# A graph network stack on 8 cores: second layer's scores from more columns of its node product and column transposes, and two masks moved from TensorE to VectorE

### What does this kernel compute?

```python
def _gat(inp, adj_mask, W, a):          # layer 0, twice; the second time with adj
    h = inp @ W
    f1, f2 = h @ a[:F_, 0], h @ a[F_:, 0]
    e = leaky_relu(f1[:, :, None] + f2[:, None, :], 0.2)
    if adj_mask is not None: e = where(adj_mask > 0, e, -9e15)
    return elu(softmax(e) @ h)

def _L1(x, adj, W, a):                  # layer 1
    Wh = einsum('bnf,hfd->bhnd', x, W)
    ei, ej = einsum('bhnd,hd->bhn', Wh, a1), einsum('bhnd,hd->bhn', Wh, a2)
    e = leaky_relu(ei[:, :, :, None] + ej[:, :, None, :], 0.2)
    e = where(adj > 0, e, -9e15)
    return elu(softmax(e) @ Wh)

def _L3(inp, adj, W1, W2, W3):          # layer 3
    e = leaky_relu((inp @ W1) @ (inp @ W2).T, 0.2)
    e = where(adj > 0, e, -1e12)
    return relu(softmax(e) @ (inp @ W3))
```

### What was edited?

Layer 1's folded weights (eight columns, high and low part) now stand behind the 256 columns of its node weights. Its node product is made graph by graph over 264 columns, in a bank each; ScalarE copies the last eight to the unit's statistics. The target terms are spread by four column transposes a graph, as in layer 0, and the source term is the bias of the leaky relu, one head at a time. The product of terms, the row tiles and the steps that wrote them are gone. In the second attention of layer 0 and in layer 3 VectorE adds the mask while it reads the scores from the bank, and the leaky relu then works in place; TensorE's mask products are gone. The tables of banks and pages and the lists of all engines are new.

```diff
-        l1_w, q_w, k_w, v_w, o_w = (split(n, FC, F) for n in ("l1_w", "q_w", "k_w", "v_w", "o_w"))
+        l1_w = split("l1_w", FC, F + 2 * HEADS)
+        q_w, k_w, v_w, o_w = (split(n, FC, F) for n in ("q_w", "k_w", "v_w", "o_w"))
...
-        fah_w = sb("fah_w", [P, FC, P], f32r)
+        fah_w = l1_w[0][:, :, F:F + 2 * HEADS], l1_w[1][:, :, F:F + 2 * HEADS]
...
-        ident_bf = sb("ident_bf", [P, P], bf16)
...
-        row0, row1 = sb("row0", [P, 1]), sb("row1", [P, 1])
-        head0, head1 = sb("head0", [P, HEADS]), sb("head1", [P, HEADS])
-        neg_lo = sb("neg_lo", [P, 1])
-        row0_s, head1_s = sb("row0_s", [P, 1]), sb("head1_s", [P, HEADS])
...
-        stat = [sb(f"stat{u}", [P, 48]) for u in range(UNITS)]
+        stat = [sb(f"stat{u}", [P, 64]) for u in range(UNITS)]
...
+        def b_f(u, g):
+            return small(u, 48 + 2 * HEADS * g, 2 * HEADS)
+
+        def b_src(u, g, h):
+            return b_f(u, g)[:, 2 * h:2 * h + 1]
+
+        def b_dst(u, g, h):
+            return b_f(u, g)[:, 2 * h + 1:2 * h + 2]
...
-                  {"1x": 1, "1f": 1, "1h": 1, "1s": 2, "1p": 2, "1v": 1, "1y": 1, "2x": 1, "2q": 1, "2k": 1, "2h": 1, "2s": 2, "2p": 2, "2v": 1, "2y": 1,
+                  {"1x": 1, "1h": 2, "1s": 2, "1p": 2, "1v": 1, "1y": 1, "2x": 1, "2q": 1, "2k": 1, "2h": 1, "2s": 2, "2p": 2, "2v": 1, "2y": 1,
...
-                def project_terms(psum, w, src, chunks):
-
-                    for c in range(chunks):
-                        nc.tensor.matmul(psum[:, 0:T], w[:, c, :], src[0][:, c, :], start=c == 0, stop=False)
-                        last = nc.tensor.matmul(psum[:, 0:T], w[:, c, :], src[1][:, c, :], start=False, stop=c == chunks - 1)
-                    return last
...
-                    score_rows(u, claim("s1", u), True).then_inc(J["s1"].full, 1)
+                    score_rows(u, claim("s1", u)).then_inc(J["s1"].full, 1)
...
-                    if u == 0:
-                        pe.wait_ge(consts_ready, 2)
-                    psum = claim("s2", u)
-                    nc.tensor.matmul(pairs(psum[:, 0:T]), ident_bf[:, :], mask_gt[:, :].unsqueeze(1).to_broadcast([P, G, N]), start=True, stop=False)
-                    score_rows(u, psum, False).then_inc(J["s2"].full, 1)
+                    score_rows(u, claim("s2", u)).then_inc(J["s2"].full, 1)
...
-                def f_l1(u):
+                def n_l1(u, g):
                     pe.wait_ge(*taken("1x", u))
+                    need_split(u, "w_l1", FC - 1)
                     need_fold(u, "fah")
-                    psum = claim("1f", u)
-                    project_terms(psum, fah_w, halves("bin1", u), FC).then_inc(J["1f"].full, 1)
+                    psum = claim("1h", u, g)
+                    project_nodes(psum, l1_w, halves("bin1", u), FC, (g,), F + 2 * HEADS).then_inc(J["1h"].full, 1)
 
                 def nodes(u, l):
                     pe.wait_ge(*taken(f"{l}x", u))
-                    need_split(u, ("w_l1", "w_v")[l - 1], FC - 1)
+                    need_split(u, "w_v", FC - 1)
                     psum = claim(f"{l}h", u)
-                    project_nodes(psum, (l1_w, v_w)[l - 1], halves(f"bin{l}", u), FC, range(G), F).then_inc(J[f"{l}h"].full, 1)
+                    project_nodes(psum, v_w, halves(f"bin{l}", u), FC, range(G), F).then_inc(J[f"{l}h"].full, 1)
 
                 def s_l1(u, g):
-                    pe.wait_ge(S["rows_ready"], at(u, 1, 0))
+
+                    pe.wait_ge(S["f_ready"], at(u, G, g))
                     psum = claim("1s", u, g)
-                    nc.tensor.matmul(psum[:, :], tile("bf", u)[:, g * N:(g + 1) * N], b_rows(u)[:, g, :], start=True, stop=True).then_inc(J["1s"].full, 1)
+                    for h in range(HEADS):
+                        last = nc.tensor.matmul(psum[:, h * N:(h + 1) * N], b_dst(u, g, h).to_broadcast([P, P]), ident[:, :], is_transpose=True,
+                                                start=h == 0, stop=h == HEADS - 1)
+                    last.then_inc(J["1s"].full, 1)
...
                     psum = claim("3s", u)
-                    nc.tensor.matmul(pairs(psum[:, 0:T]), ident_bf[:, :], mask_gt[:, :].unsqueeze(1).to_broadcast([P, G, N]), start=True, stop=False)
                     for g in range(G):
                         r = slice(g * N, (g + 1) * N)
                         for c in range(FC):
-                            last = nc.tensor.matmul(psum[:, r], cols(tile("cg", u), FC)[:, c, r], cols(tile("cw", u), FC)[:, c, r], start=False, stop=(g, c) == (G - 1, FC - 1))
+                            last = nc.tensor.matmul(psum[:, r], cols(tile("cg", u), FC)[:, c, r], cols(tile("cw", u), FC)[:, c, r], start=(g, c) == (0, 0), stop=(g, c) == (G - 1, FC - 1))
...
                 def lrelu(u, which):
-                    name = ("s1", "s2")[which]
-                    act.wait_ge(*full(name, u))
+                    if which == 0:
+                        act.wait_ge(*full("s1", u))
+                    else:
+                        act.wait_ge(*taken("s2", u))
                     for g in range(G):
                         r = slice(g * N, (g + 1) * N)
-                        last = nc.scalar.activation(z_a(u, which)[:, r], bank(name, u)[:, r], ACT.Prelu, bias=a_src(u)[:, g:g + 1], alpha=SLOPE)
-                    last.then_inc(J[name].taken, 1)
+                        src = bank("s1", u) if which == 0 else z_a(u, 1)
+                        last = nc.scalar.activation(z_a(u, which)[:, r], src[:, r], ACT.Prelu, bias=a_src(u)[:, g:g + 1], alpha=SLOPE)
+                    last.then_inc(J["s1"].taken if which == 0 else S["a2_lrelu"], 1)
...
-                def f_hi(u):
-                    act.wait_ge(*full("1f", u))
-                    room(act, "bf", u)
-                    nc.scalar.activation(tile("bf", u)[:, 0:T], bank("1f", u)[:, 0:T], ACT.Copy).then_inc(S["f_hi"], 1)
-
-                def rows_l1(u):
-                    act.wait_ge(*taken("1f", u))
-                    nc.scalar.activation(pairs(tile("bf", u)[:, 0:T]), bX(u), ACT.Identity, bias=row1[:, :], scale=row0_s[:, :])
-                    for h in (0, 1):
-                        last = nc.scalar.activation(b_rows(u)[:, :, h * N:(h + 1) * N], bX(u), ACT.Identity,
-                                                    bias=head0[:, h:h + 1], scale=head1_s[:, h:h + 1])
-                    last.then_inc(S["rows_act"], 1)
-
-                def copy_nodes(u):
-                    act.wait_ge(*full("1h", u))
-                    room(act, "wh", u)
-                    if u == 0:
+                def f_l1(u, g):
+
+                    act.wait_ge(*full("1h", u, g))
+                    nc.scalar.activation(b_f(u, g), bank("1h", u, g)[:, F:F + 2 * HEADS], ACT.Copy).then_inc(S["f_ready"], 1)
+
+                def copy_nodes(u, g):
+                    act.wait_ge(S["f_ready"], at(u, G, g))
+                    if g == 0:
+                        room(act, "wh", u)
+                    if (u, g) == (0, 0):
                         act.wait_ge(ident_ready, 2)
-                    nc.scalar.activation(tile("wh", u), bank("1h", u)[:, :], ACT.Identity, bias=plus1[:, :]).then_inc(J["1h"].taken, 1)
+                    nc.scalar.activation(tile("wh", u)[:, g * F:(g + 1) * F], bank("1h", u, g)[:, 0:F], ACT.Identity, bias=plus1[:, :]).then_inc(J["1h"].taken, 1)
 
                 def b_lrelu(u, g):
                     act.wait_ge(*taken("1s", u, g))
-                    nc.scalar.activation(tile("bz1", u, g), tile("bz1", u, g), ACT.Prelu, alpha=SLOPE).then_inc(S["b1_lrelu"], 1)
+                    for h in range(HEADS):
+                        z = tile("bz1", u, g)[:, h * N:(h + 1) * N]
+                        last = nc.scalar.activation(z, z, ACT.Prelu, bias=b_src(u, g, h), alpha=SLOPE)
+                    last.then_inc(S["b1_lrelu"], 1)
...
-                    act.wait_ge(*full("3s", u))
-                    room(act, "zc", u)
-                    nc.scalar.activation(tile("zc", u)[:, 0:T], bank("3s", u)[:, 0:T], ACT.Prelu, alpha=SLOPE).then_inc(J["3s"].taken, 1)
+                    act.wait_ge(*taken("3s", u))
+                    nc.scalar.activation(tile("zc", u)[:, 0:T], tile("zc", u)[:, 0:T], ACT.Prelu, alpha=SLOPE).then_inc(S["c_lrelu"], 1)
...
-                def zero_folds(u):
-                    link(nc.vector.memset(adj_01, 0.0))
-                    for c in range(FC):
-                        last = nc.vector.tensor_copy(fah_w[:, c, :], adj_01)
-                    link(last)
...
+                def mask_a(u):
+                    dve.wait_ge(*full("s2", u))
+                    nc.vector.tensor_tensor(pairs(z_a(u, 1)), pairs(bank("s2", u)[:, 0:T]), mask_gt[:, :].unsqueeze(1).to_broadcast([P, G, N]),
+                                            ALU.add).then_inc(J["s2"].taken, 1)
+
                 def less_max(u, which):
-                    dve.wait_ge(*taken(("s1", "s2")[which], u))
+                    if which == 0:
```

(138 more changed lines are left out.)

219 lines of the change are left out of this document (69 added, 150 removed), and 154 rows, old and new, of tables (BANK_JOBS, PAGE_TILES, names).

### Where does the old version spend its time?

One profiled execution on the slowest core, in us unless ns is written; L12 is line 12 of the kernel. 1 busy time (PEld: TensorE's weight loads), 2 busy tenths in 40 slices (PEclk: granted clock), 3 DMA queues, 4 the chain that ended last, 5 costly groups with the idle time before them and its releaser, 6 DMA issues.

```text
span 315.8 us, 7624 instructions; the slowest of 8 cores (314.3 to 315.8 us)
## 1 busy us (share of the span) xinstructions
PE 308.2 (98%) x2534; PEld 286.8 (91%) x2534; DVE 274.9 (87%) x759; ACT 268.1 (85%) x776; POOL 103.6 (33%) x145
## 2 busy tenths in 40 slices
PE   7889999999999999999999999999999999999996
PEld 7778988899898999998899899998999999899995
DVE  5589899999999999899998999999989988577745
ACT  3565878899999999898999899999998979957752
POOL 2132031120221043133357143525524417562250
PEclk9999999999999999999999999999999999999999
DMA  7988000000000000000000000000000000000014
GB/s 178 244 276 306 8 0 0 3 0 2 1 2 1 2 3 0 2 2 2 1 2 3 0 1 2 2 1 3 2 0 2 1 3 2 33 2 4 0 68 166
DMA packets 5654, 10.53 MB, mean 33 GB/s; under 512 B 752, under 2 KB 1136, under 8 KB 5616
## 3 DMA queue, kind: packets, MB, share of 16 engines
q1 hardware_dynamic: 5616, 10.04, 10.4%
HBM read 7.94 MB, written 2.10 MB: 32 GB/s over the span
## 4 chain that ended last, share of the span: by engine, by line
PE 89%; DMA 3%; ACT 2%; SPq 1%; DVE 1%; issue 1%; POOL 0%; POOLq 0%; DVEq 0%; ACTq 0%
PE bank L407 19%; PE bank L409 18%; PE bank L408 18%; PE bank L418 12%; PE bank L525 5%; DMA x<-in_x 3%; PE bank L605 3%; PE bank L560 2%; PE bank L630 2%; PE bank L643 2%; PE bank L680 2%; PE bank L695 1%; ACT page L850 1%; PE bank L590 1%; PE bank L504 1%; SPq L351 1%
## 5 line engine op out<-in xcount | busy, mean ns | idle before, releaser
L1353 POOL TENSOR_TENSOR page<-page,stat 128x512 f32<-128x512 f32 x30 | 32.4, 1080 | 71.0 <-DVE stat L1176 39.2
L418 PE MATMUL bank<-ident,page 128*128 128x128 f32 x368 | 52.6, 275 | 1.3 <-DVE page L1033 1.1
L850 ACT ACTIVATE page<-page,stat 128x128 f32<-128x128 f32 x128 | 49.8, 403 | 2.3 <-DVE stat L1171 2.3
L418 PEld LDWEIGHTS bank<-ident,page 128*128 128x128 f32 x368 | 41.7, 141 | 4.9 <-DVE page L1033 1.6
L407 PE MATMUL bank<-page_f32r,mlp_w_hi 128*128 128x256 f32 x128 | 37.4, 292 | 0.1
L409 PE MATMUL bank<-page_f32r,mlp_w_lo 128*128 128x256 f32 x128 | 35.7, 279 | 0.0
L408 PE MATMUL bank<-page_f32r,mlp_w_hi 128*128 128x256 f32 x128 | 35.7, 279 | 0.0
L1033 DVE TENSOR_SCALAR page<-x,stat 128x256 f32<-128x256 f32 x64 | 23.9, 416 | 6.6 <-POOL stat L1328 6.6
L1326 POOL TENSOR_TENSOR stat<-stat,eps_t 128x2 f32<-128x2 f32 x32 | 10.5, 328 | 54.6 <-DVE stat L1028 54.6
L407 PE MATMUL bank<-fc_w_hi,page_f32r 128*128 128x512 f32 x64 | 26.4, 413 | 1.1 <-DVE page_f32r L1055 1.1
L1343 POOL TENSOR_TENSOR page<-page,stat 128x256 f32<-128x256 f32 x16 | 9.9, 619 | 51.5 <-DVE stat L1084 51.5
(11 more groups left out here) (206 smaller groups left out, 1072.4 us busy)
## 6 DMA issues: line engine op xcount, KB each, us to landing
x<-in_x SPq DMA_DIRECT2D x8, 256.0 KB, 10.8
out<-x SPq DMA_DIRECT2D x7, 256.0 KB, 2.1
page<-in_w_mlp SPq DMA_DIRECT2D x4, 256.0 KB, 7.4
page<-in_w_fc SPq DMA_DIRECT2D x4, 256.0 KB, 7.1
fc_a<-in_a_fc SPq DMA_DIRECT2D x1, 512.0 KB, 9.8
rows<-in_rows SPq DMA_DIRECT2D x1, 512.0 KB, 12.8
page<-in_w_hand SPq DMA_DIRECT2D x1, 256.0 KB, 10.7
page<-in_w_l1T SPq DMA_DIRECT2D x1, 256.0 KB, 12.5
```

The costliest lines, as they stand in the source:

```text
L418: last = nc.tensor.transpose(psum[:, i * P:(i + 1) * P], s, ident[:, :])
L850: last = nc.scalar.activation(z[:, h * N:(h + 1) * N], z[:, h * N:(h + 1) * N], ACT.Exp, bias=row_max(u)[:, g * HEADS + h:g * HEADS + h + ...
L1353: nc.gpsimd.tensor_tensor(z, z, spread(row_inv(u)[:, g * HEADS:(g + 1) * HEADS]), ALU.mult).then_inc(S[f"b{l}_norm"], 1)
```

### What were the times without the change?

| | before |
|---|---|
| median of 3 runs (lowest to highest) | 317.44 us (316.66 to 319.08) |
| profiled execution, its own time / span of its slowest core | 317.62 / 315.8 us |
| PE / DVE / ACT / POOL busy | 98% / 87% / 85% / 33% |
| 60 to 220 us: PE busy of each 40 us | 39.96, 40.00, 40.00, 40.00 |
| the same, DVE | 37.99, 37.17, 37.91, 38.00 |
| the same, ACT | 38.54, 38.20, 37.65, 38.14 |
| 290 to 316 us: PE / DVE / ACT busy | 22.70 / 15.04 / 14.34 us |
| chain that ended last: PE | 89% |
| PE mask products (L551, L676) | x16, 128x256 bf16 |
| PE row product (L590) | x16, 128x512, mean 456 ns |
| PE products of 128x512 in a run (L408) | mean 395 ns |
| DVE passes that make the rows (L1140, L1145, L1151) | x8 each, 478, 406, 409 ns |
| DVE reduction of 128x256 (L1080) | x16, 411 ns |
| ACT steps that make the rows (L824, L828, L830) | 3.1, 4.9, 8.7 us in all |

### What happened to the run time?

Run time went up by 0.88%.

| | before | after |
|---|---|---|
| median of 7 runs (lowest to highest) | 317.12 us (316.66 to 319.08) | 320.19 us (319.99 to 320.86) |
| ratio, with its 95% interval | | 1.0088 (1.007 to 1.0105) |
| profiled execution, own time / span of its slowest core | 317.62 / 315.8 us | 320.26 / 318.4 us |
| PE / DVE / ACT busy, us | 308.2 / 274.9 / 268.1 | 310.1 / 272.2 / 268.8 |
| ACT instructions | 776 | 816 |

The account below looks back on a forecast made before the run. TensorE, busy 98% of the span, was taken as the bound, with VectorE and ScalarE at about 95%. Its net 2 to 3 us less was to come off nearly whole, giving 314.8 us, range 311.5 to 318.5.

Parts of the forecast that it names:

- TensorE's saving comes off nearly whole: Whole kernel: the likeliest end, with TensorE's 2 to 3 us less work showing almost fully in the time, 314.8 us.
- The new lists neither add nor mend much: Reordered instruction lists of all engines: claimed to cost or save little, with no size of their own.
- TensorE's own sum, 2 to 3 us less: TensorE, eight units: 3.8 and 1.9 us removed, 2.4 to 3.2 us given back, 0.3 to 0.4 us added.
- ScalarE, 0 to 4 us more: ScalarE: loses 16.7 and 9.7 us; gains 20 to 24 us of small passes, 3 to 4 of copies, about 2 of splits.
- VectorE, 3.7 us less: VectorE, each unit: loses three passes (1.29 us), gains two masks of 256 columns (about 0.41 us each).
- The way named to the other side: Heavier ScalarE and added VectorE-ScalarE hops in two attentions make TensorE wait: 320 us; slower by over 1% given 0.11.

### Why was the prediction wrong?

The forecast was 314.8 us and the kernel took 320.2 us, 0.9% more than before instead of 0.8% less.

**The main cause.** TensorE's work did get less, by 1.4 to 1.7 us, but TensorE runs one fixed list beside a ScalarE that is now busy 97% of three of the middle stretches of 40 us (38.8 to 38.9 us each; before 94 to 96%), and what it saved it lost again, and more: its waits above 20 ns rose by 1.7 to 2.0 us, the longer interval cost about as much (2.2 ns in each of some thousand products of 256 columns), and it starts 0.8 us later. Three places were tried. The largest is the leaky relu of layer 1: 64 passes of 128 columns (20.3 us) instead of 16 of 512 (9.7 us). With one pass a page (the source term left out) and nothing else changed, TensorE's stretch from its first 512-column product to its last product was 1.6 us shorter (296.21 to 294.64 us) and the kernel 1.5 us quicker; on top of the two other repairs it was 1.8 us (295.58 to 293.79 us). The second is where the tiles lie: with the pages at their old addresses the stretch was 0.9 us shorter (296.44 to 295.55 us). The third is the start: VectorE waits 2.12 us for a rounded part of the first weight, and the first 512-column product begins at 17.94 us instead of 17.12. With all three put right together the kernel took 0.999 times the time before (0.9972 to 1.0008). That is a balance and not a full account: the one pass leaves ScalarE with 259.5 us of work, 8.6 us less than before the change, and whether such a relief would have made the kernel before quicker too was not tried.

**"TensorE's saving comes off nearly whole."** This is the step that failed. TensorE was in step with the others before, with waits of 1.9 us in sum over the middle of the kernel; after the change they were 3.9 us. Even with the three repairs together, and a lighter ScalarE than before, the stretch was 293.79 us against 294.06 before: 0.3 us shorter, where the work had fallen by 1.4 to 1.7 us. So more than 1 us of the saving stayed in waits that no run assigns to a step; the new order of the lists and the added hops for the masks are both open as their cause.

**"The new lists neither add nor mend much."** They add 0.8 us at the start, by the trace: one transposition in ScalarE's list. Put right, with the old addresses, it moved the first 512-column product from 17.83 to 17.08 us and the median core's span by as much, in the timed runs too (from 317.0 to about 316.2 us); the measured time, that of the slowest core, did not fall. When the two masks were put on VectorE in the lists of before, the kernel took 329.94 us, 3.7% more, though TensorE had 1.6 to 1.8 us less to do; how much of that is the lists and how much the masks' hops, the run does not say.

**TensorE's own sum, 2 to 3 us less.** Its terms were nearly right: the four transposes take 0.44 us against 0.23 for the product they replace, the term product 3.8 us and the mask products 1.8 us went, eight columns in 96 products cost 0.35 us. The exchange in sixteen places gives back 3.3 us, so the sum is 1.9 to 2.0 us, at the lower end of what was named; pooled intervals of the trace give 1.4 to 1.7 us. What the sum lacked was a term for the interval itself. It took the interval of before for granted in all products of 256 columns, 116.3 ns in the mean, but it became 118.5 ns, since the removed constants and the wider weight had shifted the pages from 64 bytes behind a multiple of 128 to 96 bytes. In the kernel before, 32 bytes of padding alone cost 2.7 us of the stretch; in the changed kernel only 0.9 us came back when the interval did, as TensorE's waits above 20 ns grew by about 0.9 us.

**ScalarE, 0 to 4 us more.** It rose by 0.7 us (268.1 to 268.8), inside the range, though by the terms given its lower end should have been 1.4 us less, not 0. ScalarE's sum did not tell what TensorE would wait: with about the same sum before and after, TensorE's waits doubled, while ScalarE's load moved between the stretches (38.20 to 38.81 us of 40 from 100 us on, 37.65 to 35.01 from 140). Whether it is this load that counts, or that the passes lengthen the path from scores to products while the row steps that went had stood ahead of the scores, no run separates. The sizes were right: a group of four passes takes 1.27 us where one pass of 512 columns took 0.63.

```profile
80.32 1.27 ACT L830 ACTIVATE page<-page,stat 128x128 f32<-128x128 f32 x4
```

The Trainium skill, in "VectorE: DVE Perf Modes", section "The TRN2 errata", says why small passes are dear on ScalarE: a fixed cost an instruction, which "many small tiles pay" each. Its formula of 224 cycles and one a column, at 1.2 GHz, gives an estimate of 293 ns for 128 columns and 613 ns for 512. This case's traces agree for the small passes, which follow one another every 293 ns (each lasts 402 ns); the pass of 512 columns lasts 632 ns, and ScalarE's next step starts 521 ns after it, so by starts it is cheaper than the estimate.

**VectorE, 3.7 us less.** It fell by 2.7 us; its masks take 421 and 413 ns each, as reckoned. In the run that came back to the time of before the masks were still on VectorE, but its ScalarE was 8.6 us lighter. What the masks' hops cost stays open, since the one run with the masks alone mixed them with lists made for other steps.

**The way named to the other side.** It said that a heavier ScalarE and the added hops make TensorE wait, and end at 320 us. The time was that, in part by chance, for the addresses and the later start were not in it. Its mechanism is borne out for ScalarE: taking the extra passes off it gave 1.5 us, about half of what was lost. The addresses (0.9 us) and the start (0.8 us) are as much again, and the hops for the masks were neither shown to cost anything nor shown to be free.

### What carries over to other kernels?

With TensorE busy 98% beside engines at 95%, as here, a saved product is not yet saved time: ask first which engine's step ends each of TensorE's short waits, and whether the change loads that engine more there, whatever its sum of busy time does. When a change adds or removes tiles, look at the addresses of all that stand behind them and compare the intervals between products in runs (here a 32-byte shift cost 2.7 us of 294); one spare tile puts them back. Steps added by hand to a fixed list can cost far more than they save: two masks moved in the old lists cost 12 us here.
